# A four-block graph network on one core: the same instructions in another order on all four compute engines

### What is the reference?

```python
h = max(layernorm(x), 0); x = x + relu(D (A + I) D (h W0 + b0))           # layer 0
h = ...; x = x + softplus(xn Ws + (I - S_out A S_in) xn Wn), xn = LN(h)   # layer 1
h = ...; x = x + D2 A D2 (h W2) + b2                                      # layer 2
h = ...; x = x + gru(h, conv17(relu(bn(conv1 h))) + h, exp(-dist(h)) A relu(h Wmsg + b))  # layer 3
```

### What was edited?

No computing instruction is added or dropped; each engine's `body` is written in another order, and the stage to which an instruction belongs is chosen for each by itself: `on[a]` stands for group k + a - 1, and an engine may do parts of one chain a step later or earlier than another engine counts it. Waits for buffers that another wait already covers are left out, so most instructions have one wait. `pe_done` becomes `pea_done` and `peb_done`, `gates_done` becomes `gr_done`, `gz_done` and `gi_done`. The splitting of weights and the batch-norm constants move to other steps at the start. Removed lines are left out below, except in `steps`; the order before is the functions printed above. The parts are, in turn: `steps`, POOL, ACT, DVE, PE (whole round).

```diff
-for k in range(-3, 4):
+    body(k, k // 2, k % 4, {ahead: 1 <= k + ahead <= NG for ahead in range(-3, 6)})
+always = {ahead: True for ahead in range(-3, 6)}
+for k in range(-4, 4):
     peeled(k)
 with eng.Fori(1, NG // 4 - 1) as j:
     for s in range(4):
-        body(j * 4 + s, j * 2 + s // 2, s, True, True, True, True, True)
-for k in range(NG - 4, NG + 1):
+        body(j * 4 + s, j * 2 + s // 2, s, always)
+for k in range(NG - 4, NG + 4):
     peeled(k)
...
+    if on[1]:
+        pool.wait_ge(S["pea_done"], k + 1)
+        nc.gpsimd.tensor_tensor(he[:], parity(ht[:, p], 0), pe_sb[:, 0], ALU.add).then_inc(S["he_done"], 1)
+        pool.wait_ge(S["peb_done"], k + 1)
+        nc.gpsimd.tensor_tensor(ho[:], parity(ht[:, p], 1), pe_sb[:, 1], ALU.add).then_inc(S["ho_done"], 1)
+    if on[3]:
+        pool.wait_ge(S["pin1_done"], k + 3)
+        nc.gpsimd.tensor_tensor(q1[:], pin1[:], neg_half[:, 0:G], ALU.pow).then_inc(S["q1_done"], 1)
+    if on[2]:
+        pool.wait_ge(S["pin3_done"], k + 2)
+        nc.gpsimd.tensor_tensor(rs3[:], pin3[:], neg_half[:, 0:G], ALU.pow).then_inc(S["rs3_done"], 1)
+    if on[3]:
+        pool.wait_ge(S["cin_done"], k + 3)
         nc.gpsimd.tensor_tensor(crs[:, p], cin[:], neg_half[:, 0:8], ALU.pow).then_inc(S["crs_done"], 1)
...
+    if on[1]:
+        act.wait_ge(S["conv1_done"], k + 1)
+        nc.scalar.activation(inner(c1_hi), by_parity, ACT.Relu, bias=bnb[:, 0:1],
+                             scale=bns[:, 0:1]).then_inc(S["c1_hi_done"], 1)
...
+    if on[0]:
+        act.wait_ge(S["gez_done"], k)
+        nc.scalar.activation(ge[:], ge[:], ACT.Ln, bias=1.0).then_inc(S["gl_done"], 1)
+    if on[1]:
+        act.wait_ge(S["msg_psum"], k + 1)
+        nc.scalar.activation(msg[:], GR[:], ACT.Relu).then_inc(S["msg_done"], 1)
+    if on[2]:
+        act.wait_ge(S["nm2_done"], k + 2)
+        scaled(h2, x2, r2d, nm2, S["h2_done"], ACT.Relu)
+    if on[0]:
+        act.wait_ge(S["gl_done"], k)
+        nc.scalar.activation(rz[:], ge[:], ACT.Exp, scale=-1.0).then_inc(S["rz_done"], 1)
+    if on[1]:
+        act.wait_ge(S["convp_done"], k + 1)
+        nc.scalar.activation(pe_sb[:, 0], CP[:, :, 0:HALF], ACT.Identity, bias=bnb[:, 1:2],
+                             scale=bns[:, 1:2]).then_inc(S["pea_done"], 1)
+    if on[2]:
+        act.wait_ge(S["a2_done"], k + 2)
+        nc.scalar.activation(z2t[:], GR[:], ACT.Copy).then_inc(S["z2t_done"], 1)
+    if on[1]:
+        act.wait_ge(S["convp_done"], k + 1)
+        nc.scalar.activation(pe_sb[:, 1], CP[:, :, 1:HALF + 1], ACT.Identity, bias=bnb[:, 1:2],
+                             scale=bns_n[:]).then_inc(S["peb_done"], 1)
+    if on[0]:
+        act.wait_ge(S["vn_done"], k)
+        nc.scalar.activation(ne[:], vn[:], ACT.Exp, bias=gb[:, 3:4], scale=-2.0).then_inc(S["ne_done"], 1)
+    if on[1]:
+        act.wait_ge(S["cs_done"], k + 1)
+        nc.scalar.activation(cs_hi[:], cs[:], ACT.Copy).then_inc(S["cs_hi_done"], 1)
...
     if isinstance(k, int) and k == -2:
         act.wait_ge(S["w_sum_made"], 1)
         nc.scalar.activation(w_hi[:], w_raw[:], ACT.Copy).then_inc(S["weights_hi"], 1)
...
+    if on[3]:
+        act.wait_ge(S["pre_done"], k + 3)
+        nc.scalar.activation(sp_a[:], pre[:], ACT.Abs).then_inc(S["spa_done"], 1)
+        act.wait_ge(S["spa_done"], k + 3)
+        nc.scalar.activation(sp_a[:], sp_a[:], ACT.Exp, scale=-1.0).then_inc(S["spe_done"], 1)
 steps(act, body)
...
+    if on[2]:
+        dve.wait_ge(S["a0_done"], k + 2)
+        nc.vector.tensor_tensor(t0[:], XC[:], y0[:], ALU.add).then_inc(S["t0_done"], 1)
+        dve.wait_ge(S["adj_t_done"], k + 2)
+        nc.vector.tensor_scalar(cs0[:], cin[:, 0:4], 0.0, None, ALU.is_equal).then_inc(S["cs0_done"], 1)
+        dve.wait_ge(S["t0_done"], k + 2)
+        for g in range(G):
+            last = nc.vector.tensor_scalar(u0[:, g], t0[:, g], dm[:, g:g + 1], 0.0, ALU.mult, ALU.max)
+        last.then_inc(S["u0_done"], 1)
+    if on[1]:
+        dve.wait_ge(S["rs2_done"], k + 1)
+        nc.vector.tensor_tensor(r2d[:], rs2[:], crs[:, p, 0:4], ALU.mult).then_inc(S["r2d_done"], 1)
+    if on[3]:
+        dve.wait_ge(S["deg0_done"], k + 3)
+        nc.vector.tensor_tensor(pind[:, 4:8], deg[:], deg0[:], ALU.add).then_inc(S["pind_done"], 1)
+    if on[1]:
+        dve.wait_ge(S["r2d_done"], k + 1)
+        nc.vector.scalar_tensor_tensor(nm2[:], mv2[:, :, 0], -1.0, r2d[:], ALU.mult, ALU.mult).then_inc(S["nm2_done"], 1)
+    if on[2]:
+        dve.wait_ge(S["u0_done"], k + 2)
+        dve.wait_ge(x_loaded[q], (u + p + 1) * 16)
+        nc.vector.tensor_tensor(x1[:], x_in[:, q], u0[:], ALU.add).then_inc(S["x1_done"], 1)
+        dve.wait_ge(S["x1_done"], k + 2)
+        bn(x1, st1, S["st1_done"])
...
+    if on[0]:
+        dve.wait_ge(S["c1_done"], k)
+        nc.vector.tensor_tensor(cs[:], c1[:, :, 1, 0:SROW], c1[:, :, 0, 1:SROW + 1], ALU.add).then_inc(S["cs_done"], 1)
+    if on[2]:
+        dve.wait_ge(S["mvc_done"], k + 2)
+        nc.vector.tensor_tensor(pin1[:], mvc[:, :, 1], e1[:], ALU.add).then_inc(S["pin1_done"], 1)
+    if isinstance(k, int) and k == 0:
+        bn_constants()
+        low_weights(0)
+    if on[1]:
+        dve.wait_ge(S["w2_done"], k + 1)
+        for g in range(G):
+            last = nc.vector.scalar_tensor_tensor(x3[:, s, g], XC[:, g], crs[:, p, g:g + 1], x2b[:, g],
+                                                  ALU.mult, ALU.add)
+        last.then_inc(S["x3_done"], 1)
+    if on[0]:
+        dve.wait_ge(S["cs_done"], k)
+        dve.wait_ge(S["cs_hi_done"], k)
+        nc.vector.tensor_tensor(cs_lo[:], cs[:], cs_hi[:].bitcast(f32), ALU.subtract).then_inc(S["cs_lo_done"], 1)
+    if on[2]:
+        dve.wait_ge(S["q1_done"], k + 2)
+        nc.vector.scalar_tensor_tensor(nmq[:], mvc[:, :, 0], -1.0, q1[:], ALU.mult, ALU.mult).then_inc(S["nmq_done"], 1)
+    if on[3]:
+        dve.wait_ge(S["rs0_done"], k + 3)
+        dve.wait_ge(S["rsd_done"], k + 3)
+        nc.vector.tensor_tensor(r0d[:], rs0[:], rsd[:, 0:4], ALU.mult).then_inc(S["r0d_done"], 1)
+    if on[2]:
+        dve.wait_ge(S["nmq_done"], k + 2)
+        for g in range(G // 2, G):
+            last = nc.vector.tensor_scalar(z1[:, g], cc[:, g], q1[:, g:g + 1], nmq[:, g:g + 1], ALU.mult, ALU.add)
+        last.then_inc(S["z1b_done"], 1)
...
+    if isinstance(k, int) and k == 0:
+        low_weights(1)
+    if on[1]:
+        dve.wait_ge(S["rs3_done"], k + 1)
+        nc.vector.scalar_tensor_tensor(nm3[:], mv3[:, :, 0], -1.0, rs3[:], ALU.mult, ALU.mult).then_inc(S["nm3_done"], 1)
+    if on[-1]:
+        dve.wait_ge(S["zd_done"], k - 1)
+        nc.vector.scalar_tensor_tensor(flat(ot[:]), nq[:], 2.0, zd[:], ALU.mult, ALU.add).then_inc(S["ot_done"], 1)
+    if on[0]:
         dve.wait_ge(S["conv2_done"], k)
         dve.wait_ge(S["he_done"], k)
...
+        nc.vector.scalar_tensor_tensor(parity(cv, 0), CQ, bns[:, 1:2], he[:], ALU.mult, ALU.add).then_inc(S["cva_done"], 1)
+    if on[2]:
+        dve.wait_ge(S["w1n_done"], k + 2)
+        nc.vector.tensor_tensor(y1[:], XA[:], s_in[:, q].unsqueeze(2).broadcast_to([P, G, P]), ALU.mult).then_inc(S["y1_done"], 1)
...
+    if isinstance(k, int) and k == -2:
+        constants()
+    if on[3]:
+        if isinstance(k, int):
+            dve.wait_ge(S["loads_consts"], 9 * 16)
+        dve.wait_ge(S["w0_done"], k + 3)
+        for g in range(G):
+            last = nc.vector.scalar_tensor_tensor(y0[:, g], b0_bc[:], rsd[:, g:g + 1], XA[:, g], ALU.mult, ALU.add)
+        last.then_inc(S["y0_done"], 1)
+    if on[2]:
         dve.wait_ge(S["x2_done"], k + 2)
...
+        bn(x2, st2, S["st2_done"])
+    if on[1]:
+        dve.wait_ge(S["c1_done"], k + 1)
+        nc.vector.tensor_tensor(inner(c1_lo), inner(c1), inner(c1_hi).bitcast(f32), ALU.subtract).then_inc(S["c1_lo_done"], 1)
+    if on[2]:
+        dve.wait_ge(S["st2_done"], k + 2)
+        aggregate(st2, mv2, S["mv2_done"])
+        dve.wait_ge(S["mv2_done"], k + 2)
         nc.vector.tensor_scalar(pin2[:], mv2[:, :, 1], LN_EPS, None, ALU.add).then_inc(S["pin2_done"], 1)
...
+    if on[1]:
+        taps_q(3, 8)
         pe.wait_ge(S["cs_lo_done"], k + 1)
...
+        pe.wait_ge(S["pea_done"], k + 1)
+        pe.wait_ge(S["peb_done"], k + 1)
+        taps_r(0, 5)
+    if on[3]:
         pe.wait_ge(S["z1_done"], k + 3)
         pe.wait_ge(S["z1b_done"], k + 3)
         transposes(XA, z1).then_inc(S["z1t_psum"], 1)
...
+    if on[1]:
+        taps_r(5, 9).then_inc(S["conv2_done"], 1)
+    if on[3]:
         pe.wait_ge(S["z1t_done"], k + 3)
...
         per_graph(XA, lambda g: z1t[:, g], lambda g: w1n[:]).then_inc(S["w1n_done"], 1)
+        if isinstance(k, int):
+            pe.wait_ge(S["w1_sum"], 1)
+        pe.wait_ge(S["z1t_done"], k + 3)
         per_graph(GH, lambda g: z1t[:, g], lambda g: w1ns[:]).then_inc(S["w1_done"], 1)
...
+    if on[1]:
+        pe.wait_ge(S["m3_done"], k + 1)
+        per_graph(GI, lambda g: msg[:, g], lambda g: m3[:, g]).then_inc(S["a3_done"], 1)
+    if on[3]:
```

(83 more changed lines are left out.)

671 lines of the change are left out of this document (204 added, 467 removed).

### What does the profiler show before the change?

One profiled execution on the slowest core, in us unless ns is written; L12 is line 12 of the kernel. 1 busy time (PEld: TensorE's weight loads), 2 busy tenths in 40 slices (PEclk: granted clock), 3 DMA queues, 4 the chain that ended last, 5 costly groups with the idle time before them and its releaser, 6 DMA issues.

```text
span 1056.1 us, 21972 instructions
## 1 busy us (share of the span) xinstructions
PE 961.8 (91%) x6784; PEld 886.0 (84%) x6784; DVE 893.4 (85%) x3388; ACT 757.8 (72%) x1602; POOL 335.2 (32%) x301
## 2 busy tenths in 40 slices
PE   2589999999989999999989999899998999999984
PEld 1479889889988998888988989888897899989883
DVE  7778988899888999798988899889988898998643
ACT  3367777778867777777777877677886777788752
POOL 3233333333322333332333333233332233333100
PEclk9779999999999999999999999999999999999998
DMA  4000011011101101101110110110110111000000
GB/s 150 21 21 20 13 31 32 21 32 31 32 12 31 31 21 31 32 12 30 31 29 25 31 31 11 33 31 21 31 31 14 30 31 31 21 11 11 11 11 20
DMA packets 53272, 29.04 MB, mean 28 GB/s; under 512 B 2338, under 2 KB 52898, under 8 KB 53026
## 3 DMA queue, kind: packets, MB, share of 16 engines
q1 hardware_dynamic: 53154, 27.55, 8.9%
HBM read 19.15 MB, written 8.39 MB: 26 GB/s over the span
## 4 chain that ended last, share of the span: by engine, by line
PE 53%; DVE 17%; ACT 14%; issue 10%; DVEq 0%; POOL 0%; ACTq 0%
PE bank_a L846 5%; PE bank_conv L851 5%; PE bank_a L840 5%; PE bank_conv L853 4%; PE bank_conv L852 4%; ACT h L390 4%; ACT rz L475 3%; PE bank_c L846 3%; PE bank_hn L846 3%; DVE st L593 2%; PE bank_r L852 2%; PE bank_r L851 2%; DVE zd L742 2%; PE bank_r L853 2%; PE bank_z L851 2%
## 5 line engine op out<-in xcount | busy, mean ns | idle before, releaser
L851 PE MATMUL bank_conv<-c_hi,w_hi 128*128 128x264 f32 (+1 forms) x544 | 164.2, 302 | 10.4 <-ACT pe_sb L485 9.3
L852 PE MATMUL bank_conv<-c_lo,w_hi 128*128 128x264 f32 (+1 forms) x544 | 156.6, 288 | 0.0
L853 PE MATMUL bank_conv<-c_hi,w_lo 128*128 128x264 f32 (+1 forms) x544 | 156.6, 288 | 0.0
L345 POOL TENSOR_TENSOR x2b<-x,b_bc 128x512 f32<-128x512 f32 x32 | 41.3, 1290 | 289.0 <-issue 216.9
L851 PEld LDWEIGHTS bank_conv<-c_hi,w_hi 128*128 128x128 f32 x544 | 103.2, 190 | 16.8 <-ACT pe_sb L485 15.0
L851 PE MATMUL bank_conv<-cs_hi,w_hi 128*128 128x256 f32 x288 | 92.7, 322 | 21.2 <-DVE cs_lo L750 21.2
L852 PEld LDWEIGHTS bank_conv<-c_lo,w_hi 128*128 128x128 f32 x544 | 102.9, 189 | 0.0
L853 PEld LDWEIGHTS bank_conv<-c_hi,w_lo 128*128 128x128 f32 x544 | 102.5, 188 | 0.0
L390 ACT ACTIVATE z<-cc,nmq,q 128x128 f32<-128x128 f32 x64 | 28.1, 486 | 94.4 <-DVE nmq L754 94.4
L372 POOL TENSOR_TENSOR rs<-pin,neg_half 128x4 f32<-128x4 f32 x32 | 32.2, 1008 | 173.4 <-DVE pin L781 173.4
L593 DVE BATCH_NORM_STATS2 st<-x 128x6 f32<-128x128 f32 x384 | 82.8, 278 | 2.2
(11 more groups left out here) (217 smaller groups left out, 3207.7 us busy)
## 6 DMA issues: line engine op xcount, KB each, us to landing
x_in<-in_x SPq DMA_DIRECT2D x32, 256.0 KB, 2.9
adj_in<-in_adj SPq DMA_DIRECT2D x32, 256.0 KB, 3.2
out<-x SPq DMA_DIRECT2D x32, 256.0 KB, 2.3
w_raw<-in_conv_t SPq DMA_DIRECT2D x1, 1088.0 KB
w_raw<-in_ih_t SPq DMA_DIRECT2D x1, 384.0 KB
w_raw<-in_hh_t SPq DMA_DIRECT2D x1, 192.0 KB
b_bc<-in_rows SPq DMA_DIRECT2D x2, 64.0 KB, 2.8
w<-in_w_t SPq DMA_DIRECT2D x1, 64.0 KB, 3.0
```

The source lines that it names most:

```text
L345: nc.gpsimd.tensor_tensor(x2b[:], x2[:], b2_bc[:].unsqueeze(1).broadcast_to([P, G, P]), ALU.add).then_inc(S["x2b_done"], 1)
L851: nc.tensor.matmul(dst, w_hi[:, w], hi, start=start, stop=False)
L852: nc.tensor.matmul(dst, w_hi[:, w], lo, start=False, stop=False)
L853: return nc.tensor.matmul(dst, w_lo[:, w], hi, start=False, stop=stop)
```

### What were the times without the change?

| | us |
|---|---|
| median of 3 runs (lowest to highest) | 1057.74 (1056.87 to 1058.37) |
| the profiled execution | 1057.84 |
| its span, first to last instruction | 1056.1 |
| PE busy in the span | 961.8 |
| DVE busy | 893.4 |
| ACT busy | 757.8 |
| POOL busy | 335.2 |
| mean granted clock of TensorE, share of full speed | 0.981 |

### What happened to the run time?

Faster: a run takes 4.0% less time than it did.

The changed kernel takes **1015.39 us** (median of four executions, 1014.81 to 1015.71) against 1057.38 us before: a ratio of 0.9601, 95% interval 0.9584 to 0.9618. The forecast was 1018 us. The profiled execution took 1015.61 us, 42.2 us less than the profiled one before; its span is 1013.8 us.

What follows compares the result with a forecast made beforehand. PE was taken to bound the kernel, held twice a step by ACT and a nearly full DVE queue. Steps -42.3, back edges +5.5, filling +5.5, emptying -8.5: -39.8 us from 1057.84 gives 1018 us, range 1002 to 1046.

Steps and rivals of the forecast that it cites:

- The ordinary step: A step without back edge falls from 30.33 to 28.82 us: -42.3 us over 28 steps, bounds -25.8 and -46.5.
- leftover waits: Waits of PE allowed for in each new step beyond its own work of 28.67 us: 0.15 us.
- The links: Every wait of PE's new round on another engine's result is covered, with 0.1 to 1.8 us to spare.
- DVE's need: DVE's work per step falls by 2.1 to some 25.4 us, so DVE can stand for 3.3 us.
- The back edges: At the loop's five jumps PE's and DVE's stands are paid separately, 4.4 against 3.3 us: +5.5 us, bounds 0 and +8.
- The filling: Before the fourth mark, w_hi and half of w_lo delay the first group: +5.5 us, bounds 0 and +9.5.
- The emptying: After the last mark, shorter PE blocks and an earlier rz: -8.5 us, bounds -4 and -9.4.
- The first one: Rival: a thin link (h2, z2t or pe_sb on ACT) fails every step, PE stands 0.8 us; 1040 us, chance 0.21.
- The second one: Rival: DVE becomes the bound, needing 31.3 us per step with its waits for POOL; 1087 us, chance 0.12.
- Its point of decision: The second rival decides from DVE stands of 4.8 us in a step on, 30.2 us a round.

Runs made afterwards that it cites:

- the loopless run: The changed kernel with its loop written out, same instructions and order, no branch taken: 984.68 us.
- the run with cs_lo later: The changed kernel with one DVE instruction, cs_lo, moved from behind x3 to behind pin3: 1063.91 us.
- the run with seven pairs: The changed kernel with seven small DVE instructions moved so that seven more follow directly the one whose result they read: 1026.75 us.
- e1: Not a run: a small DVE instruction, one of the seven moved against the changed kernel, placed ahead of rn; that kernel took 1026.75 us.

### Why was the prediction right, and where not?

The sum was 42.3 + 8.5 - 5.5 - 5.5 = 39.8 us of gain; measured by the marks it is 46.2 + 9.3 - 14.5 + 1.3 = 42.3. That the total is near is luck: two misses of opposite sign, 9.0 us at the back edges and 6.8 us in the filling, almost cancel.

**The ordinary step: right.** PE's own work was put at 28.67 us and the step takes 28.68; the loopless run shows PE with no wait in 28 steps. The 0.15 us of leftover waits that I added are not there: -46.2 us (28 x 1.65) instead of -42.3, inside the bound of -46.5.

**The links: right in the changed kernel.** Measured from the producer's end to the reader's start there: z2t 0.10 us (forecast 0.1), y0 0.50 (0.4), c_lo 0.84 (0.6), cs_lo 1.07 (0.9 to 1.0), z1 1.8 (1.7), y1 0.67 (0.6), xh3 1.00 (1.0), pe_sb 0.51 (0.6). Not all of such a gap is spare: at cs_lo 0.27 us of it are not, as the run with cs_lo later shows. The results of a2 come 0.31 us behind its last start, where I had 0.2. One link I did not size, h2 to a2 with 0.44 us, and that is the one where DVE's jump shows.

**DVE's need: the term was mis-sized.** I had DVE's busy 27.45 us fall by 2.1 to 25.4. Over 28 steps it falls from 27.43 to 26.08, 1.35 us, since part of what a dependent neighbour costs is no busy time. The stand at y0 is 1.8 us (forecast some 2). That DVE had 3.3 us to spend anywhere was wrong, as the run with seven pairs shows.

**The back edges: this step failed.** "PE's is 1.9 us as it is" did not hold. DVE's part is right in kind (paid by itself, a step away) and less than forecast, 1.9 us against 2.5. PE's is 4.3 us on average: 2.3 us for the first stand because PE has only 1.3 us of queued work at the new place, up to 1.1 us for a second stand, and the lower clock behind three of five. 31.2 us in five against 16.7 before: +14.5 us where I had +5.5, beyond the bound of +8. Both things that I left out can be seen in the trace of the kernel before. PE has a second stand there too, 16 matmuls behind the first, at four of the five back edges, which my 1.9 us leaves out:

```profile
PE bank_c L840 <- issue: 1.8, 4, 0.6
```

And the granted clock falls there behind one back edge, in a step of 34.47 us; so that the new order leaves PE no emptier in ordinary steps was no ground to put the clock at nothing.

**The filling: this step was mis-sized.** Its mechanism is there: from the first mark to the second it is 30.6 us against 24.8, the second mark itself comes 4.7 us later, and w_hi alone is worth 4.1 us, one for one (forecast 2.8). What w_lo's half costs there no run separates. Left out was that the steps behind it, still within the filling, are shorter as well. The stretches from the second to the third and on to the fourth mark, kernel before, then changed kernel:

```profile
54.64:84.93 30.29, 27.09 (x170) 25.00 (x170) 23.93 (x113) 18.35 (x42) 11.07 (x10) 0.79 0.06 18
84.93:114.98 30.05, 29.12 (x211) 26.81 (x209) 25.84 (x98) 23.41 (x50) 9.76 (x9) 1.00 0.07 19
```

```profile
59.27:85.43 26.16, 24.16 (x174) 22.45 (x174) 23.32 (x97) 18.31 (x43) 14.18 (x11) 0.94 0.07 21
85.43:113.69 28.26, 28.26 (x210) 26.51 (x209) 24.67 (x102) 23.72 (x51) 11.03 (x10) 1.00 0.07 20
```

4.1 and 1.8 us come back there. The first mark is 1.1 us earlier, which is no more than it varies; from the first mark to the fourth it is 85.0 us against 85.2. So the term is about 0 (-1.3 us as it stands in the sum), just outside the bounds 0 and +9.5, where I had +5.5. The granted clock of the third step (0.94 against 0.79) is at most a part of it: in the run whose PE body begins behind the r products this step takes 26.92 us at 0.90, and in the kernel before with cs_lo moved it takes 30.04 us at 0.88. Why the old order took an ordinary step's time there was not tried.

**The emptying: right.** 75.2 us became 65.9 (forecast 66.7). In the changed kernel the last group's r products start at 995.87 and its ot is transposed at

```profile
1009.10 1.12 PE L810 MATMUL bank_b<-ident,ot 128*128 128x128 f32 x4 [6.78 <-DVE ot L712]
```

13.2 us later, where the earlier trace rows has 15.8 from 1035.53 to 1051.36. The chain from rz's end to these transposes takes 5.9 us in both; rz ends 2.6 us sooner behind the start of the r products (forecast 1.8).

**The rivals.** The first one's mechanism exists, and its price of 0.8 us a step was good (0.88 with dist moved back), but the new order does not have it. The second one did not occur. Its point of decision, 4.8 us of DVE stands in sum, was wrongly put: with seven more dependent pairs, 0.53 us of busy time, the step already grew, at y1.

### What carries over to other kernels?

When a wait is the last of a step, find the next link round the same loop before pricing its removal: one instruction moved alone won 0.2%, and the same move as part of an order in which every link is covered belongs to a change of 4%. Price a loop's back edge by engine as the branch's time less the work already queued there: let the jump lie behind long instructions and away from waits, or inside a stand that is there anyway. Then look for a second stand behind it, which this price does not hold, and write the loop out if the code may grow (here 31 us of 1015). In a schedule added up from a trace, do not count the whole gap from a result to its reader as spare (0.27 us of cs_lo's were not), and check every queue link by link, not by its idle sum.

### What did the runs show of the hardware?

PE's branch took 3.3 to 4.0 us at every place, but the stand it caused was 0.6 to 2.5 us, by what was queued. A second stand followed 16 matmuls later (0.2 to 1.1 us, in the kernel before and the changed one), 4 matmuls later (2.3 to 2.8 us) or not at all in two kernels whose loop body begins at the same instruction of PE, and not at all where it begins at a2. Code in a straight line showed no such stand over 28 steps.

An instruction on DVE can be held by one on POOL. In the changed kernel, DVE and POOL beside each other (start us, us):

```profile
490.93 0.74 POOL L369 TENSOR_TENSOR he<-ht,pe_sb 128x256 f32<-128x256 f32 x1 [2.13 <-ACT pe_sb L453]
491.45 0.25 DVE L637 TENSOR_SCALAR e<-mv 128x4 f32<-128x4 f32 x1
...
492.12 0.74 POOL L371 TENSOR_TENSOR ho<-ht,pe_sb 128x256 f32<-128x256 f32 x1 [0.45 <-ACT pe_sb L460]
...
492.50 0.67 DVE L647 TENSOR_TENSOR cs<-c 128x288 f32<-128x288 f32 x1
```

and in the run with seven pairs, where e1 begins earlier in he and cs lies behind ho:

```profile
193.22 0.74 POOL L369 TENSOR_TENSOR he<-ht,pe_sb 128x256 f32<-128x256 f32 x1 [2.65 <-ACT pe_sb L453]
193.48 0.50 DVE L632 TENSOR_SCALAR e<-mv 128x4 f32<-128x4 f32 x1
...
195.28 0.45 DVE L644 TENSOR_TENSOR cs<-c 128x288 f32<-128x288 f32 x1
```

e1 takes 0.25 or 0.50 us (0.16 where neither is beside it) and ends in both cases 0.02 to 0.03 us behind the end of he; cs takes 0.67 us beside ho, ending 0.31 us behind it, and 0.45 when it begins behind it. The Trainium skill, "SBUF — State Buffer", section "Who interferes with whom", says that DVE and POOL share a pair of ports which one of them holds for a whole instruction; these rows agree. It costs nothing here, as it falls within the spare of cs_lo, but the order on one engine decides what meets what on another.
